# Attention output divided with dimensions on partitions, context operands built in layer 0, the maxima's turn moved

### Which function is being tuned?

```python
def _mha(x, y, ..., causal):                      # layer 1, H = 16, D = 32
    xn = _ln(x, lnx_g, lnx_b)
    yn = _ln(y, lny_g, lny_b)
    q = jnp.einsum('bsc,hcd->bhsd', xn, wq)
    k = jnp.einsum('btc,hcd->bhtd', yn, wk)
    v = jnp.einsum('btc,hcd->bhtd', yn, wv)
    a = jax.nn.softmax(jnp.einsum('bhsd,bhtd->bhst', q, k) * D ** (-0.5), axis=-1)
    if causal:
        a = a * mask                              # keys later than the query
    o = jnp.einsum('bhst,bhtd->bhsd', a, v)
    x_out = x + o @ li1_w + li1_b
    h = gelu(_ln(x_out, ln3_g, ln3_b) @ li2_w + li2_b)
    return x_out + h @ li3_w + li3_b
x = _ln(xx, ln1_g, ln1_b)
x = x + _mha(x, x, a1_..., causal=True)           # 256 keys
x = _ln(x, ln2_g, ln2_b)
return x + _mha(x, ee, a2_..., causal=False)      # ee: the context, 512 keys

attn = softmax(einsum('bhnd,bhmd->bhnm', qh, kh) * scale)   # layer 2, D = 64, 512 context keys
out = einsum('bhnm,bhmd->bhnd', attn, vh) @ Wo + bo

hidden = silu(gate_out) * up_out                  # layer 0 feed-forward
return nvfp4_linear(hidden, down_w, s_in_down[0]) # quantises hidden in blocks of 16
```

### What was edited?

- The turn of a chunk's output to tokens on partitions (O) is gone. Its division is event N: on VectorE, in SBUF, a reciprocal over 128 x 256 sums and a product of 128 x 256, half a chunk after E, with dimensions on partitions. The result is laid out as `project_out` reads it, so `turn_y` is left only where other attentions use it.
- T of a chunk stands after the second step behind the chunk's last one instead of the first, and ahead of W and E instead of behind them. The scores by key follow those by query by `n_steps + 2` steps instead of `n_steps + n_steps // 2`.
- The normalised context, its turn, and the keys and values of layer 1's attention to the context are made in the feed-forward of layer 0: the normalisation beside the gate and up products, the rest beside the quantising of the hidden values, where twelve matmuls of `keep_busy` go.

```diff
--- before.py
+++ after.py
@@ -773,26 +778,22 @@
                 return chunk, i // R, (i + R // 2 + behind) % R
 
             events = []
-            for s in range(total + behind + 2 * n_steps):
+            for s in range(total + 3 * n_steps):
                 if s < total or 0 <= s - behind < total:
                     events.append(("SU", s))
-                n, i = divmod(s - behind - n_steps, n_steps)
+                n, i = divmod(s - 1, n_steps)
                 if i == 0:
-                    events += [("O", n - 1)] * (0 <= n - 1 < len(chunks)) + [("V", n)] * (0 <= n < len(chunks))
-                n, i = divmod(s - behind - n_steps - n_steps // 2, n_steps)
-                if i == 0:
-                    events += [("W", n), ("E", n)] * (0 <= n < len(chunks))
-                    m = s // n_steps - 1
-                    events += [("T", m)] * (0 <= m < len(chunks))
-            turns = [e for e in events if e[0] in "TO"]
-            before = {e: turns[i - 1] for i, e in enumerate(turns) if i}
+                    events += [("T", n - 1)] * (0 <= n - 1 < len(chunks))
+                    events += [("W", n - 3), ("E", n - 3)] * (0 <= n - 3 < len(chunks))
+                if i == n_steps // 2:
+                    events += [("V", n - 2)] * (0 <= n - 2 < len(chunks)) + [("N", n - 3)] * (0 <= n - 3 < len(chunks))
...
@@ -850,7 +845,8 @@
 
                     def turn_shift(n):
                         pe.wait_ge(parts_ready.sem, parts_ready.at(n + 1))
-                        turn_bank_free(("T", n))
+                        if n:
+                            pe.wait_ge(shift_ready.sem, shift_ready.at(n))
                         turned = ps[:, 7, 0:P].bitcast(BF16)
                         for t in range(2):
...
@@ -895,13 +891,6 @@
                             last = weigh(ps[at:at + SLOT, 6, S:2 * S], ones[:, :], fold(n, at // slot), at, False, True)
                         last.then_inc(*summed.up())
 
-                    def turn_out(n):
-                        pe.wait_ge(out_copied.sem, out_copied.at(n + 1))
-                        turn_bank_free(("O", n))
-                        for t in range(2 if D == 8 else 4):
-                            last = nc.tensor.transpose(ps[:, 7, tokens(t)], out_sb[:, n % 2, tokens(t)], ident)
-                        last.then_inc(*out_turned.up())
-
...
@@ -961,9 +948,8 @@
                         elif kind == "E":
                             act.wait_ge(summed.sem, summed.at(n + 1))
                             if n >= 2:
-                                act.wait_ge(out_turned.sem, out_turned.at(n - 1))
-                            cols = slice(0, S if D == 8 else 2 * S)
-                            nc.scalar.copy(out_sb[:, n % 2, cols], ps[:, 6, cols]).then_inc(*out_copied.up())
+                                act.wait_ge(out_done.sem, out_done.at(n - 1))
+                            nc.scalar.copy(out_sb[:, n % 2, :], ps[:, 6, :]).then_inc(*out_copied.up())
...
-                        elif kind == "O":
+                        elif kind == "N":
                             b, g = chunks[n]
-                            dve.wait_ge(out_turned.sem, out_turned.at(n + 1))
-                            turned = ps[:, 7, 0:S].rearrange("p (t j s) -> p t j s", t=2, s=slot)
-                            r_ = rden[:, :, 0:R]
-                            if D == 8:
-                                sums = turned[:, :, :, 8]
-                            else:
-                                sums = ps[:, 7, S:2 * S].rearrange("p (t j x) -> p t j x", t=2, x=slot)[:, :, :, 0]
-                            chain(dve, dve_step, nc.vector.reciprocal(r_, sums))
-                            into = y[g * R * D // 512]
-                            at = g * R * D % 512
-                            dst = into[:, 2 * b:2 * b + 2, at:at + R * D].rearrange("p t (j d) -> p t j d", d=D)
-                            rb = r_.unsqueeze(3).broadcast_to([P, 2, R, D])
-                            nc.vector.tensor_tensor(dst, turned[:, :, :, 0:D], rb, MUL).then_inc(*out_done.up())
-
-
-        masked = arena[:, 4096:6144].rearrange("p (u a q) -> p u a q", u=8, a=2)
+                            out, sums = out_sb[:, n % 2, 0:S], out_sb[:, n % 2, S:2 * S]
+                            dve.wait_ge(out_copied.sem, out_copied.at(n + 1))
+                            chain(dve, dve_step, nc.vector.reciprocal(sums, sums))
+                            nc.vector.tensor_tensor(outT(g)[:, b * S:(b + 1) * S], out, sums, MUL).then_inc(*out_done.up())
...
+        context_keys = [arena[:, 4096:5120], arena[:, 5120:6144], arena[:, 10240:11264], arena[:, 11264:12288]]
+        context_values = [big_v[:, 2048:4096], yT[:, 4:8, :].rearrange("p g t -> p (g t)")]
+
+        def context_operands32(w):
+
+            def turned(bank, h):
+                if h == 0:
+                    nc.tensor.wait_ge(loaded[0].sem, loaded[0].at(0))
+                for t in range(4):
+                    last = nc.tensor.transpose(bank[0:64, tokens(t)], ctx_normed[:, 4 * h + t, :], ident)
+                return last
+
+            def turned_taken(bank, h):
+                return nc.scalar.activation(ctxnT[0:64, h * BANK:(h + 1) * BANK], bank[0:64, :], ACT.Identity,
+                                            bias=w("a2_lny_b", 64), scale=w("a2_lny_g", 64))
+            items = [("act", lambda bank, h=h: turned(bank, h), lambda act, bank, h=h: turned_taken(bank, h))
+                     for h in range(2)]
+
+            def keys(bank, g, a):
+                if g == a == 0:
+                    nc.tensor.wait_ge(act_freed.sem, act_freed.at(2))
+                return project(bank, w("a2_wk"), g, ctxnT[:, a * BANK:(a + 1) * BANK])
+            for g in range(4):
+                for a in range(2):
+                    items.append(("act", lambda bank, g=g, a=a: keys(bank, g, a),
+                                  lambda act, bank, g=g, a=a: nc.scalar.copy(context_keys[g][:, a * BANK:(a + 1) * BANK], bank)))
+            for t in range(8):
+                items.append(("act", lambda bank, t=t: mm(bank, ctxnT[:, tokens(t)], w("a2_wv")),
+                              lambda act, bank, t=t: nc.scalar.copy(context_values[t // 4][:, t % 4 * 512:(t % 4 + 1) * 512], bank)))
+            return items
 
         def rows32(Wq, Wk, Wv, srcT, kvT, Lk):
...
+            kT = [arena[:, 2048 + 512 * g:2560 + 512 * g] for g in range(4)] if Lk == S else context_keys
 
...
             items = []
+
+            def add(product, dst):
+                who = "dve" if len(items) % 2 else "act"
+                items.append((who, product, taken(dst, who)))
             for g in range(4):
-                def product(bank, g=g):
-                    return project(bank, Wq, g, srcT)
-                who = "dve" if len(items) % 2 else "act"
-                items.append((who, product, taken(qT[:, g, :], who)))
-            for g in range(4):
-                for a in range(B * Lk // BANK):
-                    def product(bank, g=g, a=a):
-                        return project(bank, Wk, g, kvT[:, a * BANK:(a + 1) * BANK])
-                    who = "dve" if len(items) % 2 else "act"
-                    items.append((who, product, taken(kT[:, g, a * BANK:(a + 1) * BANK], who)))
-            for t in range(B * Lk // P):
-                def product(bank, t=t):
-                    return mm(bank, kvT[:, tokens(t)], Wv)
-                who = "dve" if len(items) % 2 else "act"
-                items.append((who, product, taken(big_v[:, t * 512:(t + 1) * 512], who)))
+                add(lambda bank, g=g: project(bank, Wq, g, srcT), qT[:, g, :])
+            if Lk == S:
+                for g in range(4):
+                    add(lambda bank, g=g: project(bank, Wk, g, kvT), kT[g])
+                for t in range(4):
+                    add(lambda bank, t=t: mm(bank, kvT[:, tokens(t)], Wv), big_v[:, t * 512:(t + 1) * 512])
             products(items)
...
-        def turn_y(groups, group0=0, bias=None, y=y):
-
-            items = []
-            for g in range(groups):
-                def product(bank, g=g):
-                    for t in range(NT):
-                        last = nc.tensor.transpose(bank[:, tokens(t)], y[:, t, tokens(g)], ident)
-                    return last
-
-                def take(act, bank, g=g):
-                    if bias is None:
-                        return nc.scalar.copy(yT[:, group0 + g, :], bank)
-                    return nc.scalar.activation(yT[:, group0 + g, :], bank, ACT.Identity, bias=bias)
-                items.append(("act", product, take))
-            products(items)
+        def turn_y(bias):
+
+            def product(bank):
+                for t in range(NT):
+                    last = nc.tensor.transpose(bank[:, tokens(t)], y[:, t, 0:P], ident)
+                return last
+            products([("act", product, lambda act, bank: nc.scalar.activation(yT[:, 0, :], bank, ACT.Identity, bias=bias))])
...
```

(112 more changed lines are left out.)

14 lines of the change are left out of this document (2 added, 12 removed).

### What does the profiler show before the change?

The page is one execution under the profiler, slowest core; times in us unless marked ns, Lnnn a source line. Parts: engine busy times, 40 slices in busy tenths (PEclk is TensorE's granted clock), DMA queues, the critical chain, the costliest instruction groups (busy, mean ns, idle before and its releaser), DMA issues. The chain is left out here.

```text
span 1047.4 us, 16751 instructions
## 1 busy us (share of the span) xinstructions
PE 885.1 (85%) x6397; PEld 523.4 (50%) x6403; DVE 519.4 (50%) x1259; ACT 433.4 (41%) x658; POOL 221.9 (21%) x291
## 2 busy tenths in 40 slices
PE   5898985357897689986989889999789798799798
PEld 3562443134655346654437356666645476244476
DVE  4686855745522466724522655553256313586322
ACT  3362762022433225543541434443248332177432
POOL 5200000002660018870000035555200400000000
PEclk9998995687878899999899999999899899899899
DMA  5820003050000000000400400000050030420000
GB/s 157 207 57 1 1 1 142 0 211 1 1 1 1 1 0 2 2 1 15 109 1 1 194 1 2 2 1 1 13 146 10 15 79 1 130 97 1 1 1 11
DMA packets 10350, 42.36 MB, mean 40 GB/s; under 512 B 2040, under 2 KB 6008, under 8 KB 8904
## 3 DMA queue, kind: packets, MB, share of 16 engines
q1 hardware_dynamic: 9968, 40.12, 12.3%
q10 hardware_dynamic: 304, 1.18, 0.4%
HBM read 37.10 MB, written 4.19 MB: 39 GB/s over the span
## 5 line engine op out<-in xcount | busy, mean ns | idle before, releaser
L292 PE MATMUL ps<-arena 96*128 96x256 bf16 (+4 forms) x1472 | 254.9, 408 | 7.8 <-PEq L105 3.2
L292 PEld LDWEIGHTS ps<-arena 32*128 32x128 f32 (+2 forms) x1472 | 162.3, 166 | 54.8 <-DVE negmax L705 19.1
L978 DVE TENSOR_REDUCE negmax<-ps 128x1 f32<-128x512 f32 (+1 forms) x160 | 106.3, 687 | 99.5 <-PE ps L292 98.6
L705 DVE TENSOR_REDUCE negmax<-ps 128x1 f32<-128x512 f32 (+1 forms) x192 | 125.8, 686 | 39.4 <-PE ps L292 37.0
L292 PE MATMUL ps<-onesb 128*128 128x512 bf16 x243 | 85.5, 471 | 68.2 <-PEq L105 45.5
L959 ACT ACTIVATE probs<-ps 128x512 f32<-128x512 f32 x140 | 79.9, 597 | 126.9 <-PE ps L292 126.7
L688 ACT ACTIVATE probs<-ps 128x1024 f32<-128x1024 f32 x96 | 97.6, 1019 | 37.7 <-PE ps L292 37.1
L292 PEld LDWEIGHTS ps<-onesb 128*128 128x128 bf16 x243 | 24.1, 111 | 109.8 <-issue 71.6
L292 PE MATMUL ps<-xnT,weights_odd 128*128 128x512 f32 x160 | 73.7, 593 | 2.2 <-PEq L105 1.4
L931 POOL TENSOR_TENSOR arena<-probs,consts 128x256 f32<-128x256 f32 x32 | 20.4, 636 | 230.1 <-ACT probs L959 230.1
L1717 ACT ACTIVATE probs<-ps,weights_odd 128x512 f32<-128x512 f32 x64 | 44.0, 687 | 58.7 <-PE ps L292 58.6
(11 more groups left out here) (266 smaller groups left out, 1279.0 us busy)
## 6 DMA issues: line engine op xcount, KB each, us to landing
weights_odd<-in_w_L1f SPq DMA_DIRECT2D x1, 5120.0 KB, 14.7
weights_odd<-in_w_L2f SPq DMA_DIRECT2D x1, 4954.0 KB, 15.9
weights_odd<-in_w_L3f SPq DMA_DIRECT2D x1, 4180.0 KB, 15.3
weights_even<-in_w_L1x SPq DMA_DIRECT2D x1, 3594.0 KB, 11.7
arena<-q_scratch SPq DMA_DIRECT2D x24, 96.0 KB
arena<-context_q_scratch SPq DMA_DIRECT2D x24, 96.0 KB
context_k_scratch<-yT SPq DMA_DIRECT2D x4, 384.0 KB, 3.6
weights_even<-in_w_L2x SPq DMA_DIRECT2D x1, 1056.0 KB, 8.0
```

Of the source, the lines that this page charges most:

```text
L292: return nc.tensor.matmul(out, lhsT, rhs, start=start, stop=stop, skip_group_check=skip)
L705: nc.vector.tensor_reduce(negmax[:, chunk % 2, t, j:j + per_bank], ps[:, n % 2, :].rearrange("p (a k) -> p a k", k=Lk), AX, MAX, negate=Tr ...
L978: nc.vector.tensor_reduce(into, scores, AX, MAX, negate=True).then_inc(*reduced.up())
```

### What were the times without the change?

| stretch of the span, us | what runs | TensorE busy | VectorE busy | ScalarE busy | granted clock |
|---|---|---|---|---|---|
| 0 to 1047.4 | all (the profiled execution took 1049.21 us) | 885.1 | 519.4 | 433.4 | 0.926 |
| 184 to 210 | layer 0: quantising the hidden values | 7.83 | 19.84 | 2.38 | 0.67 |
| 245 to 318 | attention, layer 1 with itself | 63.23 | 31.28 | 26.21 | 0.75 |
| 343 to 376 | context turned, operands of layer 1 with the context | 24.34 | 14.21 | 9.87 | 0.84 |
| 376 to 476 | attention, layer 1 with the context, and turning its output | 90.71 | 53.63 | 45.77 | 1.00 |
| 590 to 735 | attention, layer 2 (from inside its operands) | 140.22 | 75.96 | 62.72 | 1.00 |

### What did the forecast say?

The prediction took TensorE to set the pace in the attentions of layers 1 and 2. Its terms, 30 + 16 + 14 + 3 + 4 - 4 = 63 us off 1045.7, gave 983 us, between 962 and 1009.

### Did it help?

The edit saved 4.6% of the run time.

The kernel after took 996.53 us (median of 4 runs, 995.33 to 997.15) against 1046.47 us before: a ratio of 0.954, with a 95% interval from 0.948 to 0.960. The kernel before scatters from 1034.93 to 1048.22 us. The profiled execution of after took 996.65 us over a span of 994.8 us.

The account below looks back on a forecast made before the run.

Parts of the forecast that it names:

- the sum: Whole kernel: 30 + 16 + 14 + 3 + 4 - 4 = 63 us off 1045.7 us.
- The operands land beside VectorE's quantising and cost little there: Layer 0: context keys and values moved there save 14 us, the turning block 3 us, normalisation about 4 us.
- The charge: 4 us added for the table load, the lost warming matmuls and a later gate phase.
- Output transposes, 0.66 us a chunk, 21 us in all: Attentions of layers 1 and 2: four transposes leave each of 32 chunks, with most of the maxima wait 21 us.
- Most of the 0.50 us wait for the split maxima goes: Attentions of layers 1 and 2: TensorE mostly stops waiting for the split maxima, 10 to 16 us more.
- ScalarE's queue: Attentions: the maxima's copy queues behind an exponential just before the scores needing it, 5 us taken back.
- The division hides beside the weighing of the values: Attentions: VectorE's 1.9 us reciprocal and 0.4 us product fit beside 1.95 us of weighing; three score banks cover the rest.
- Attention, 30 us less in all: Attentions of layers 1 and 2: all gains there less the amount taken back, about 30 us.
- The output is no longer turned again: After the attentions: sixteen groups of four transposes and the entries of four blocks go, about 16 us.

### Why was the prediction right, and where it was not?

The forecast was 983 us, 63 us less, between 962 and 1009; measured were 996.53 us, 50 us less. The main cause of the gain is that work was taken out of TensorE's way: of the 52.6 us between the two traces the attentions give 24.0, the operands moved into layer 0 give 16.9 net of their cost there, the end of turning the output again gives 8.2, and 3.5 lie in unchanged work. Sixteen key and value products, the context's turn and its normalisation left layer 1 for layer 0: the stretch from the first projection's end to the first maxima of the attention to the context fell from 55.8 to 38.9 us, and with that part alone the kernel took 1020.7 us against 1047.5. That kernel also gained 10 us in layer 1's first attention, where a stretch of low clock went (0.94 granted against 0.75). The three attentions gained by the removed transposes and, in layer 1, by the new order of the maxima's turn: with the old order put back into the new kernel it took 1011.8 us instead of 996.5.

That the total fell into the range is in part luck. The order gained more in layer 1 than the sum held, and a slow stretch of the kernel before went that the sum did not know of; a new stretch of low clock in the same stage and a projection at a lower clock took more than that back.

Point by point, in the two traces:

- *The operands land beside VectorE's quantising and cost little there (14, 3 and 4 us less, 4 us charged).* Right: 13.6, 3.3 and 3.2 us less, and 3.2 us more in layer 0. The charge was right, and for its reasons. The gate phase ran later behind its table load (178.25 instead of 175.97 us) and the quantising started 1.05 us later; most of the rest was the lost warming matmuls: the 16 transposes and 32 matmuls of the down projection ran in 3.65 and 5.66 us, and in 1.94 and 3.81 us once twelve matmuls were put back ahead of them.
- *Output transposes, 0.66 us a chunk, 21 us in all.* Right in size where TensorE sets the pace: 7.61 to 7.02 us a chunk in layer 2 with the division and the old order, and 9.70 to 9.12 us in the attention to the context between the kernels with the new order. Those 24 chunks give 14 us. In layer 1's first attention it gave nothing: with the old order a steady chunk is 6.49 us with the transposes and without.
- *Most of the 0.50 us wait for the split maxima goes (10 to 16 us), less 5 us for ScalarE's queue.* The mechanism was right and its size was wrong, in both directions. In layer 2 the 0.50 us wait became a 0.64 us wait for the copy that stands behind an exponential, and the order alone made a chunk 7.75 instead of 7.61 us: a loss of 2 us over sixteen chunks. In layer 1 it gave more: with the order alone the steady chunk fell from 6.49 to 5.52 us with 256 keys and from 10.02 to 9.70 us with 512.
- *The division hides beside the weighing of the values.* Right in layer 2 and with 512 keys. Wrong with 256 keys, where a chunk is 5 to 6 us and VectorE has 1.74 us of reciprocal, 0.42 us of product and four maxima of 0.66 us in it: VectorE was busy for 5.87 of 6 us, and a chunk took 5.84 us with GpSimd's fold halved, 0.32 us more than with the order alone and the old division. The sum had taken the free half of VectorE from layer 2 and carried it over to a stage with another balance.
- *Attention, 30 us less in all.* 24.0 us: 8.6, 8.1 and 7.3. The missing part lies in layer 1's first attention. With the order alone that stage took 49.5 us; with everything it took 59.3. Once TensorE no longer turns the output it can run at 4.9 to 5.2 us a chunk (the second and third chunk with half of GpSimd's fold left out took 5.15 and 4.93 us), while GpSimd needs 5.2 us with the whole fold (41.6 us busy for eight chunks). GpSimd then works without a gap, a cast of the maxima waits 4.80 us instead of 0.19, TensorE idles 3.67 us and its granted clock falls to 0.50 (1.2 of 2.4 GHz) for some 10 us. Those two chunks took 8.44 and 9.05 us, against 4.93 and 5.46 us with half the fold; the last chunk and the end of the stage, at a clock that fell again, lost another 6.7 us against that kernel. Giving TensorE three more matmuls a chunk there brought the stage to 51.0 us, and halving GpSimd's fold to 45.5 us, with a granted clock of 1.00 up to 300 and 294 us, that is to the end of the stage or nearly so.
- *The output is no longer turned again, 16 us less.* This step missed by most: 8.2 us (2.4, -0.3 and 6.0). Four transposes of the whole output per group did go. But a reciprocal and a product of the last chunk (2.2 us) stand there now, in which TensorE has nothing to do, and the projection behind it runs at a lower granted clock: 6.33 instead of 3.81 us for the same 32 matmuls after the attention to the context. The old transposes had bridged that gap. With ten matmuls in each such gap and twelve in layer 0 the kernel took 989.4 us, and the three places gave 12.8 us instead of 8.2.

The Trainium skill says in "TensorE: Matmul & The Clock Gate", section "What's actually happening", that the throttled clock is the default and activity releases it; the two projections above agree, 6.33 us behind an idle 3.22 us and 3.81 us behind matmuls. The Trainium skill says in "SBUF — State Buffer", section "SBUF: two separate sides", of a pair of ports that VectorE shares with GpSimd that it is an exclusive lock: a VectorE instruction in a two-port mode, or with two inputs in SBUF against a GpSimd instruction that reads SBUF, and a GpSimd instruction block each other, and whichever starts first has the pair for the whole instruction. Casts of 0.53 to 0.67 us beside GpSimd instructions of 0.64 to 0.74 us, where the same cast took 0.18 us beside an idle GpSimd, agree. The long one does not: 4.80 us is seven GpSimd instructions in a row, and there the measurement decides.

What stays open: in the new kernel the granted clock of layer 1's first attention falls a second time, at about 291 us, with no idle time of TensorE over 0.42 us in the 15 us ahead of it, and this is about half of what the stage lost. It did not fall there with GpSimd's fold halved or with three more matmuls a chunk, but no run takes that second fall apart. A long cast is not needed for a fall in this stage either: with the old order put back the clock was 0.50 from 270 to 282 us although no cast took over 0.28 us, and the kernel before has such a stretch from 258 to 270 us. Nor is it shown why one cast waits through seven GpSimd instructions when the one ahead of it, in the same unbroken row, took 0.53 us. How much of the gain is the low clock of the traced execution of before (1049.21 us at a mean of 0.926) is open too. The parts that nobody changed were 3.5 us shorter (2.1 and 1.4), inside the scatter of the kernel before.

### What carries over to other kernels?

Work that an engine does only to be busy, or that happens to lie in a gap, can also hold the clock (here 2.5 us for one projection) and pace the others: before taking it out, look at what the engine does next and at which engine becomes the slowest. Cost a division or any new work against the engine's free time in each stage by itself; the same 2.2 us were free in a chunk of 7.2 us and set the pace in one of 5.8 us. When a wait is removed by an earlier place in the order, read what stands ahead of the next link on its own engine, here an exponential of 0.60 us.

### What was not expected of the hardware?

- A VectorE cast of 128 x 8 values waited through seven GpSimd instructions (4.80 us), not one, and ended with GpSimd's first gap. The cast ahead of it took 0.53 us though GpSimd had no gap there either. The same long cast waited 4.82 us in the run with the warming matmuls, 2.25 us with three more matmuls a chunk on TensorE, and 0.67 us at most with half the fold.
- More work on TensorE made the kernel faster twice: 24 matmuls in layer 1's first attention took 7.5 us off, 42 in four gaps took 7.1 us off.
- VectorE's reciprocal took 1744 ns for 256 columns and 0.95 us for 128, so it goes by the column, at 6.2 ns for each of the further 128.
